# Layer 2 of a graph network: target rows copied out of PSUM by ScalarE, made one group ahead; SyncE's loads reordered

## The edit

In layer 2 ScalarE copies each half of the target rows from the bank into a ring of two groups in SBUF (`near`), and VectorE's product reads that ring in place of PSUM. TensorE makes the target rows of the next group in the present step, after the maximum has been turned and reduced. TensorE's wait for a free bank is on the copy, not on the product. ScalarE takes up two copies of 512 columns per group, one between the exponentials and the rescaling, one after the rescaling. In both layers the loads of the indices stand later in SyncE's order, two groups back in layer 1 and three in layer 2, and the relation scales one group back, so that the load of local rows waits behind neither the gathers nor the scales of its own neighbours. VectorE's order of work is not changed.

```diff
 # hgt_pass (layer 2), SyncE; layer 1 likewise with load_index two groups back
-                for j in range(RING):
-                    sp.wait_ge(hots, i * RING + (j + 1))
-                    sp.dma_start(rows[:, j % 2, :], ...)
-                    sp.wait_ge(scaled, i * RING + (j + 1))
-                    sp.dma_start(rel[:, j % 2, :, :], ...)
-                    for q in range(U):
-                        sp.wait_ge(gathered[j][q], i * 16 + 16)
-                    sp.sem_inc(landed, 1)
-                    sp.dma_start(idx[:, j, :], ...)
+                for j in range(RING):
+                    load_rows(i, j)
+                    load_rel(*back(i, j, 1))
+                    load_index(*back(i, j, 3))
 # VectorE
-                dve.wait_ge(spread, i * (2 * RING) + (2 * j + h + 1))
+                dve.wait_ge(copied, i * (2 * RING) + (2 * j + h + 1))
                 nc.vector.tensor_tensor(prod[:, j % 2, h * HALF:(h + 1) * HALF, :], there[:, j, h * HALF:(h + 1) * HALF, 0:F],
-                                        ps[:, WORK, :].rearrange("p (q f) -> p q f", q=HALF), ALU.mult).then_inc(multiplied, 1)
+                                        near[:, j % 2, h * HALF:(h + 1) * HALF, :], ALU.mult).then_inc(multiplied, 1)
 # ScalarE
+            def copy_half(i, j, h, first):
+                act.wait_ge(spread, i * (2 * RING) + (2 * j + h + 1))
+                if not first:
+                    act.wait_ge(multiplied, i * (2 * RING) + (2 * j + h - 3))
+                nc.scalar.activation(near[:, j % 2, h * HALF:(h + 1) * HALF, :], ps[:, WORK, :].rearrange("p (q f) -> p q f", q=HALF),
+                                     ACT.Copy).then_inc(copied, 1)
+
+            def step(before, ahead, n):
+                if before is not None:
+                    rescale = weigh(*before, n)
+                if ahead is not None:
+                    copy_half(*ahead, 0, n is not None and n < 1)
+                if before is not None:
+                    rescale()
+                if ahead is not None:
+                    copy_half(*ahead, 1, n is not None and n < 1)
 # TensorE
             def target_half(i, j, blocks, h, first):
                 if not first:
-                    pe.wait_ge(multiplied, i * (2 * RING) + (2 * j + h))
+                    pe.wait_ge(copied, i * (2 * RING) + (2 * j + h))
-            def turn(i, j):
+            def turn(i, j, more):
                 pe.wait_ge(topped, i * RING + (j + 1))
+                pe.wait_ge(copied, i * (2 * RING) + (2 * j + 4 if more else 2 * j + 2))
-            def group(now, before, older, first):
-                if now is not None:
-                    blocks = load(*now)
-                    pe.wait_ge(hots, now[0] * RING + (now[1] + 3))
-                    target_half(*now, blocks, 0, first)
+            def group(ahead, before, older, more=True):
                 if older is not None:
                     olds = load(*older)
                     add(*older, olds, (0,))
                 if before is not None:
-                    if now is not None:
-                        pe.wait_ge(multiplied, now[0] * (2 * RING) + (2 * now[1] + 1))
-                    turn(*before)
+                    turn(*before, more)
+                if ahead is not None:
+                    blocks = load(*ahead)
+                    pe.wait_ge(hots, ahead[0] * RING + (ahead[1] + 3))
+                    if before is not None:
+                        pe.wait_ge(reduced, before[0] * RING + (before[1] + 1))
+                    target_half(*ahead, blocks, 0, False)
                 if older is not None:
                     add(*older, olds, (1,))
-                if now is not None:
-                    if before is not None:
-                        pe.wait_ge(reduced, before[0] * RING + (before[1] + 1))
-                    target_half(*now, blocks, 1, False)
+                if ahead is not None:
+                    target_half(*ahead, blocks, 1, False)
                 if older is not None:
                     add(*older, olds, (2, 3, 4, 5, 6, 7))
```

More of the change, by code:

```diff
@@ L1263, in _, with load_rows, load_index @@
                 sp.dma_start(idx[:, j, :], g["src"][:, j * U:(j + 1) * U]).then_inc(indexed[j], 16)
-            with sp.Fori(0, LOOPS) as i:
-                for j in range(RING):
-                    sp.wait_ge(hots, i * RING + (j + 1))
-                    sp.dma_start(rows[:, j % 2, :], g["loc_row"][ds((i * CH + j * U) * P, U * P)].rearrange("(o n) -> o n", o=1)
-                                 .to_broadcast([P, U * P])).then_inc(rows_in[j % 2], 16)
-                    for q in range(U):
-                        sp.wait_ge(gathered[j][q], i * 16 + 16)
-                    sp.sem_inc(passed, 1)
-                    sp.dma_start(idx[:, j, :], g["src"][:, ds(i * CH + (CH + j * U), U)]).then_inc(indexed[j], 16)
+            def load_rows(i, j):
+                sp.wait_ge(hots, i * RING + (j + 1))
+                sp.dma_start(rows[:, j % 2, :], g["loc_row"][ds((i * CH + j * U) * P, U * P)].rearrange("(o n) -> o n", o=1)
+                             .to_broadcast([P, U * P])).then_inc(rows_in[j % 2], 16)
+            def load_index(i, j):
+                for q in range(U):
+                    sp.wait_ge(gathered[j][q], i * 16 + 16)
+                sp.sem_inc(passed, 1)
+                sp.dma_start(idx[:, j, :], g["src"][:, ds(i * CH + (CH + j * U), U)]).then_inc(indexed[j], 16)
+            for j in range(RING):
+                load_rows(0, j)
+                if j >= 2:
+                    load_index(0, j - 2)
+            with sp.Fori(1, LOOPS) as i:
+                for j in range(RING):
+                    load_rows(i, j)
+                    load_index(*((i, j - 2) if j >= 2 else (i - 1, j + RING - 2)))
+            for j in range(RING - 2, RING):
+                load_index(LOOPS - 1, j)
             for j in range(RING):
@@ L2287, in hgt_pass @@
         hot_s = c.sb("hot_s" + tag, [P, 2, U, P])
+        near = c.sb("near" + tag, [P, 2, U, F])
         prod = c.sb("prod" + tag, [P, 2, U, F])
@@ L2306, in hgt_pass @@
         rescaled, placed, added, lowered = c.sem("rescaled" + tag), c.sem("msg_placed" + tag), c.sem("added" + tag), c.sem("lowered" + tag)
-        prepared, starts = c.sem("prepared" + tag), c.sem("starts_spread" + tag)
+        prepared, starts, copied = c.sem("prepared" + tag), c.sem("starts_spread" + tag), c.sem("near_copied" + tag)
         gathered = [[c.sem(f"fetched{j}_{q}_" + tag) for q in range(U)] for j in range(RING)]
@@ L2320, in _, with load_rows, load_rel, load_index @@
                 sp.dma_start(idx[:, j, :], g["src"][:, j * U:(j + 1) * U]).then_inc(indexed[j], 16)
-            with sp.Fori(0, LOOPS) as i:
-                for j in range(RING):
-                    sp.wait_ge(hots, i * RING + (j + 1))
-                    sp.dma_start(rows[:, j % 2, :], g["loc_row"][ds((i * CH + j * U) * P, U * P)].rearrange("(o n) -> o n", o=1)
-                                 .to_broadcast([P, U * P])).then_inc(rows_in[j % 2], 16)
-                    sp.wait_ge(scaled, i * RING + (j + 1))
-                    sp.dma_start(rel[:, j % 2, :, :], records[:, ds(i * CH + j * U, U), :]).then_inc(rel_in[j % 2], 16)
-                    for q in range(U):
-                        sp.wait_ge(gathered[j][q], i * 16 + 16)
-                    sp.sem_inc(landed, 1)
-                    sp.dma_start(idx[:, j, :], g["src"][:, ds(i * CH + (CH + j * U), U)]).then_inc(indexed[j], 16)
+            def load_rows(i, j):
+                sp.wait_ge(hots, i * RING + (j + 1))
+                sp.dma_start(rows[:, j % 2, :], g["loc_row"][ds((i * CH + j * U) * P, U * P)].rearrange("(o n) -> o n", o=1)
+                             .to_broadcast([P, U * P])).then_inc(rows_in[j % 2], 16)
+            def load_rel(i, j):
+                sp.wait_ge(scaled, i * RING + (j + 1))
+                sp.dma_start(rel[:, j % 2, :, :], records[:, ds(i * CH + j * U, U), :]).then_inc(rel_in[j % 2], 16)
+            def load_index(i, j):
+                for q in range(U):
+                    sp.wait_ge(gathered[j][q], i * 16 + 16)
+                sp.sem_inc(landed, 1)
+                sp.dma_start(idx[:, j, :], g["src"][:, ds(i * CH + (CH + j * U), U)]).then_inc(indexed[j], 16)
+            def back(i, j, n):
+                return (i, j - n) if j >= n else (i - 1, j + RING - n)
+            for j in range(RING):
+                load_rows(0, j)
+                if j >= 1:
+                    load_rel(0, j - 1)
+                if j >= 3:
+                    load_index(0, j - 3)
+            with sp.Fori(1, LOOPS) as i:
+                for j in range(RING):
+                    load_rows(i, j)
+                    load_rel(*back(i, j, 1))
+                    load_index(*back(i, j, 3))
+            load_rel(LOOPS - 1, RING - 1)
+            for j in range(1, RING):
+                load_index(LOOPS - 1, j)
             for j in range(2):
@@ L2453, in _ @@
         def _(act):
```

(39 more changed lines are left out.)

## The program it belongs to

```python
attn = jnp.einsum('ehd,ehd->eh', Q[edge_dst], K[edge_src])
attn = attn * rel_scale[edge_rel] / np.sqrt(DH)
attn = attn - jax.lax.stop_gradient(jnp.max(attn))
attn_exp = jnp.exp(attn)
attn_sum = jax.ops.segment_sum(attn_exp, edge_dst, num_segments=n)
msg = (attn_exp / (attn_sum[edge_dst] + 1e-16))[..., None] * V[edge_src]
out = jax.ops.segment_sum(msg, edge_dst, num_segments=n)
```

## The kernel as it stood

| what | value |
|---|---|
| device time, median of 3 | 8964.21 us (8955.28 to 9008.51) |
| the profiled execution's own time | 8921.02 us |
| its span | 8919.3 us |
| PE, PEld busy | 65%, 54% |
| DVE, ACT, POOL busy | 55%, 13%, 53% |
| DMA queues moved, on average | 85 GB/s |
| edge loops of layer 1, with what lies between its two steps | 1580 to 4640 us |
| edge loop of layer 2 | 5852 to 7456 us |

### Its profile

How to read it: one execution, slowest core, us unless ns; L and a number is a source line. 1 busy time by engine, 2 the same in 40 slices (tenths; PEclk the granted TensorE clock), 3 DMA queues, 4 the chain that set the end, 5 groups by cost and what they waited for, 6 DMA issues and landing times. The chain is left out here.

```text
span 8919.3 us, 135336 instructions
## 1 busy us (share of the span) xinstructions
PE 5759.0 (65%) x29121; PEld 4800.6 (54%) x29122; DVE 4892.4 (55%) x17321; ACT 1170.7 (13%) x3276; POOL 4736.5 (53%) x4627
## 2 busy tenths in 40 slices
PE   5555555667777667667777999756666666344334
PEld 4555555456666656555564666456556665333233
DVE  6555554455555545555556888645445544454445
ACT  1111111011111101111111222200000002000001
POOL 2555554455555345555543777444444442666664
PEclk6555555687778777878778999855655556555555
DMA  5444444333333233333332444333333333333332
GB/s 162 95 93 93 95 93 126 89 93 91 94 94 95 69 91 96 93 89 91 94 78 42 61 61 62 82 79 87 86 86 86 85 86 67 75 75 77 73 73 48
DMA packets 919111, 759.36 MB, mean 85 GB/s; under 512 B 585479, under 2 KB 750483, under 8 KB 916979
## 3 DMA queue, kind: packets, MB, share of 16 engines
q0 software_dynamic: 233264, 421.09, 19.8%
q1 hardware_dynamic: 677068, 327.25, 16.0%
q10 hardware_dynamic: 8704, 10.11, 0.3%
HBM read 676.11 MB, written 80.55 MB: 85 GB/s over the span
## 5 line engine op out<-in xcount | busy, mean ns | idle before, releaser
L1286 POOL DMA_INDIRECT there<-table_wide,idx x1664 | 1596.7, 960 | 1450.6 <-DVE prod L1309 624.9
L1377 PE MATMUL ps<-here,hot_t 128*128 x3328 | 1223.3, 502 | 679.3 <-DVE there L1328 638.3
L2345 POOL DMA_INDIRECT there<-table_wide,idx x832 | 793.3, 954 | 947.3 <-DVE msg L2421 457.0
L1328 DVE TENSOR_TENSOR there<-there,ps 128x512 f32<-128x512 f32 x832 | 571.4, 687 | 1216.9 <-PE ps L1377 428.0
L1377 PEld LDWEIGHTS ps<-here,hot_t 128*128 128x128 f32 x3328 | 733.9, 244 | 799.2 <-issue 712.7
L709 POOL DMA_INDIRECT rec<-out_recd,posd x806 | 803.4, 997 | 599.0 <-ACT out_recd L689 333.1
L2964 POOL DMA_INDIRECT there<-table_narrow,idx x832 | 791.1, 951 | 590.9 <-issue 244.1
L1385 PE MATMUL ps<-relu,hot_s 128*128 128x128 f32 x3328 | 898.6, 363 | 134.9 <-DVE hot_s L1317 95.1
L3121 PE MATMUL ps<-here,hot_t 128*128 x1664 | 442.1, 442 | 798.4 <-DVE prod L3045 328.5
L1385 PEld LDWEIGHTS ps<-relu,hot_s 128*128 128x128 f32 x3328 | 694.7, 242 | 328.6 <-issue 276.2
L3121 PEld LDWEIGHTS ps<-here,hot_t 128*128 128x128 f32 x1664 | 374.4, 319 | 867.4 <-issue 867.2
(11 more groups left out here) (510 smaller groups left out, 9828.7 us busy)
## 6 DMA issues: line engine op xcount, KB each, us to landing
locrows<-loc_row SPq DMA_DIRECT2D x416, 256.0 KB
krowd<-key_row SPq DMA_DIRECT2D x201, 256.0 KB
there<-table_wide,idx POOLq DMA_INDIRECT x2496
src_rows1a<-slot_src_row SPq DMA_DIRECT2D x52, 512.0 KB
lrowd<-lo_row SPq DMA_DIRECT2D x201, 128.0 KB
attr_raw<-in_edge_attr SPq DMA_DIRECT2D x201, 128.0 KB
there<-table_narrow,idx POOLq DMA_INDIRECT x832
rec<-out_recd,posd POOLq DMA_INDIRECT x806
```

Of the source, the lines that this page charges most:

```text
L1286: nc.gpsimd.indirect_dma_start(there[:, j, q, :], None, table, bass.IndirectOffsetOnAxis(idx[:, j, q:q + 1], 0)).then_inc(gathered[j][q], 16)
L1328: nc.vector.tensor_tensor(pair, pair, ps[:, WORK, :], ALU.add).then_inc(summed, 1)
L1377: last = nc.tensor.matmul(ps[:, WORK, (q % 2) * 2 * F:(q % 2 + 1) * 2 * F], hot_t[:, j % 2, q * P:(q + 1) * P], here[:, :, :].rearrange("p ...
L2345: nc.gpsimd.indirect_dma_start(there[:, j, q, :], None, table, bass.IndirectOffsetOnAxis(idx[:, j, q:q + 1], 0)).then_inc(gathered[j][q], 16)
```

## Timing with the edit

The edit cost 1.4% of the run time.

The change made the kernel slower: 9102.01 us against 8979.24 us (medians of ten executions each), a ratio of 1.0143 with a 95% interval of 1.0119 to 1.0168. The ratio is that of the means of nine executions each, without one slow execution of either kernel (9560.22 us and 10986.21 us). The same pair was timed again later and gave 1.0139 (1.0109 to 1.0168). The profiled execution took 9077.97 us, with a span of 9076.1 us.

What follows compares the result with a forecast made beforehand. VectorE was taken to set the group's length in layer 2's edge loop (104 groups, 15.4 us each). Of at most 63.5 us of its waits for TensorE, half, some 30 us, was counted: 8964 less 30 is 8934 us, range 8850 to 9000.

Steps and rivals of the forecast that it cites:

- The step that failed: Layer 2's first product starts 3.3 us after its target rows stood in the bank, so having them earlier doesn't release it.
- the doubt: Layer 2, VectorE's idle time before products: 627 us labelled gathered rows, perhaps wrongly; whatever holds VectorE there, the change leaves.
- The saving: Layer 2, VectorE's waits for TensorE at second product and turned maximum: at most 63.5 us go, half counted, some 30.
- The way to slower: Layer 2: turned maximum waits for the second copy, behind rescaling and older adds; 9070 us; slower by over 1% given 0.12.
- That ring: Layer 2: waits running from turned maximum through second copy and rescaling to older adds, closing at 1 us a group.
- ScalarE's copies: Layer 2: 208 added copies at about 688 ns, 143 us on an engine busy 107 of 1604, off the path.
- The new order of the loads: SyncE's changed order of loads: nothing was expected from it in layer 1.

## Review

### Why the prediction was wrong

The prediction was 8934 us, no change or a little faster; the kernel became 1.4% slower.

**The main cause of the measured outcome.** In layer 2 the change hangs both VectorE (its one-hots) and ScalarE (its rescaling) on the signal of TensorE's last add, and puts the rescaling, the first add, the second copy and the turned maximum behind that signal, ahead of the values that let the next gathers begin. While gathers are issued that signal comes late, 5.94 us (median) after the matmul's modelled end, and in 94 of 102 cases 2.63 to 2.94 us after the eighth and last gather of a group's burst has started. A group went from 15.50 to 17.03 us (means), 158 us over the loop. In the groups that can be split, 1.46 us of the growth is a release of VectorE that comes later after the burst's start (10.16 to 11.62 us), and 0.15 us the way from that release to the last values (4.77 to 4.92 us); this way would have become shorter, as a product of 0.7 us has left it, had the turned maximum not moved behind the rescaling, an add and a copy. With the turned maximum and the second copy put ahead of the rescaling, that way took 3.70 us in place of 4.83 (medians) and the kernel 1.0055 times the kernel before, on another chip than the 1.014. With the gathers also begun a pair of values at a time the ratio was 0.992, against 1.0139 for the changed kernel on the same chip. With the gathers left out every signal of TensorE in the loop of the changed kernel came within 0.01 us. The longer way costs without them, too: a group then took 9.07 us in the kernel before and 11.57 us in the changed one, so the late signal is not needed for the change to lose.

**The step that failed.** The prediction said that the first product starts 3.3 us after its target rows stood in the bank, so that having them a group earlier doesn't release it. It took the end of the matmul's row for the moment at which VectorE may know of it. The signal moved at 6608.90 and the product started at 6608.93: the signal of the target rows was what it waited for. Of 657 us that VectorE stood idle ahead of the first products in the loop, 596 us ended in this way. The Trainium skill, Perfetto Trace Analysis, "Summary: the profiler window per engine type", says that for TensorE the profiler reports an estimated end and that the actual end and the semaphore's propagation are hidden from it. The trace agrees: the row ended at 6605.66, and the wait behind it was on no row. The Trainium skill, TensorE: Matmul & The Clock Gate, "Why this matters for your kernels", gives a model of the tail that semaphore increments add to a matmul cut into tiles; for one tile and one increment it makes 56 ns, an estimate. The changed kernel without gathers shows no more than that (0.01 us after the modelled end); beside gathers the measurement, 5.94 us by the median, decides.

**What was right in the doubt and wrong in what followed.** It doubted that gathered rows were the releaser, rightly: in the changed kernel the product that reads them waits 13.0 us in all, in place of 697.2. But it went on that whatever holds VectorE, gathers or instructions, the change leaves. It did not leave it, since it was a signal whose place in the order of work the change moves.

**The saving.** VectorE's waits for TensorE at the second product and at the turned maximum were to shrink by up to 63.5 us. The one at the product did go: VectorE now waits 13.0 us ahead of both products together. The wait at the turned maximum grew, from 40.9 to 110.1 us, because that maximum now stands behind the rescaling, one add and a copy.

**The way to slower.** The prediction named it: the turned maximum waits for the second copy, which stands behind the rescaling and the older adds; it priced that at 1 us a group, 9070 us, and gave slower 12%. That ring did close: with the turned maximum and the second copy put ahead of the rescaling, the way from release to values was 1.1 us shorter. The mechanism was right and its price near the measured loss, its chance was set too low. That the price came near is in part luck, as the ring in the prediction held no late signal, and the loss is the sum of a later release, a longer way and the product that left it.

**The copies and the loads.** ScalarE's copies were put at 143 us of busy time and took 124.4 us (598 ns each). They were called off the path. With TensorE's old order they are on it: the copy alone makes the kernel 0.54% slower. In the changed order the first products wait 13.0 us in all, but the second copy stands ahead of the turned maximum. The new order of the loads changes nothing that shows, as was forecast for layer 1: with it alone, in both layers, the ratio is 1.0009 (0.9986 to 1.0032).

### What to carry to other kernels

Where an engine's idle time ends at no row's end, compare which engines start at the same instant and what single semaphore the code has both wait for; a "DMA" label before an instruction that reads nothing a DMA writes is a sign that the releaser is a late signal. In a loop with a slow handoff, don't ask whether an operand can be had earlier, but what stands behind the handoff: keep ahead of it all that doesn't need it (here the turned maximum and the copy), and start early what begins the next round (here the gathers). Time such repairs beside the kernel that they repair, on the same chip.

### What the runs showed of the hardware that was not expected

- Semaphore updates of TensorE's matmuls came late while GpSimd issued gathers into SBUF, and at once without. In the changed kernel's loop the signal of the adds came 5.94 us after the modelled end by the median and 7.3 us at most; with the gathers left out every signal came after 0.01 us, in 409 of 409 cases. The signals of VectorE's and ScalarE's instructions in the same loops came at once (medians of 0.01 us). In layer 1, at 3009.80 to 3009.98 us of the kernel before, four updates of TensorE came about 0.06 us apart, for matmuls whose rows had ended 5.2 to 8.1 us earlier, as from a queue that is let go. What holds them stays open: the issue of gathers and their traffic were not separated, nor a late signal from a matmul that really ends late. Against any indirect transfer being enough speaks the stage between the layers, 4680 to 5800 us, where GpSimd's indirect DMAs out of SBUF are busy 700 us and none of the 767 signals on record of TensorE's costliest line there came over 1 us late.
- Without gathers the kernel before ran the loop of layer 2 at a mean granted clock of 0.77 of the full 2.4 GHz and the changed one at 0.60, and TensorE was busy 812.90 us and 1016.52 us for the same matmuls. So the order with the longer waits also had the lower clock; these are single executions on two chips, and what of the 258 us between the loops is the clock's is not shown.
